# Combination of the experts' rows moved into layer 1's program, ahead of each pass

## What was changed

`moe_combine` is gone. The sixteen gathers are issued by POOL at the start of layer 1's program, ahead of the rows of the position table, into one tensor `c_x` that holds all sixteen tiles. DVE's multiply, add and statistics (`sums`), ACT's roots (`combined_roots`) and DVE's normalisation (`norms`) for the first pass stand ahead of pass 0; those of pass t+1 are put between the steps of pass t. `x3` is neither written nor loaded, and `x2`, the positions and the gate weights stay allocated through layer 1. The loops over passes of TensorE, ACT and DVE, which ran one pass as code and three in a loop of the engine, are written out.

```diff
-def moe_combine(nc, dram, x2, pos, wtop):
-    ...
-def layer1_attention(nc, dram, constants, pool_share):
+def layer1_attention(nc, dram, constants, pool_share, x2, tile_pos, wtop):
...
-        x = two("x", [P, QT, D])
+        x = sb("x", [P, TT, D])
...
         @block.sync
-            def load_x(b, p):
-                ...
             for p in range(2):
-                load_x(p, p)
                 load_c(p, p)
             with sp.Fori(0, PASSES - 1) as t:
-                for p in range(2):
-                    sp.wait_ge(s_x_read[p], t + 1)
-                    load_x(2 * t + 2 + p, p)
                 for p in range(2):
                     store(t, p, (t + 1) * STEPS1 + 4)
                     load_c(2 * t + 2 + p, p)
...
         @block.tensor
                 for p in range(2):
-                    pe.wait_ge(s_x[p], 16 * t + 16)
-                    turn(t, p, 0, x)
+                    pe.wait_ge(s_x[p], t + 1)
+                    turn(t, p, 0, x[:, 4 * t + 2 * p:4 * t + 2 * p + 2])
...
-            one_pass(0, True)
-            with pe.Fori(1, PASSES) as t:
-                one_pass(t, False)
+            for t in range(PASSES):
+                one_pass(t, t == 0)
...
         @block.scalar
+            def combined_roots(t):
+                own = slice(4 * t, 4 * t + 4)
+                act.wait_ge(s_cmv, 4 * t + 4)
+                act.activation(clnv[:, own], cmv[:, own, 1], ACT.Ln, bias=eps[:]).then_inc(s_clnv, 1)
+                act.wait_ge(s_clnv, t + 1)
+                act.activation(crstd[:, own], clnv[:, own], ACT.Exp, scale=-0.5).then_inc(s_crstd, 1)
...
                     act.copy(v[p][:], pm[p][:]).then_inc(s_copied[p], 1)
+                if t + 1 < PASSES:
+                    combined_roots(t + 1)
...
+            act.wait_ge(s_w, 1)
+            combined_roots(0)
...
         @block.vector
+            def sums(t):
+                for i in range(4 * t, 4 * t + 4):
+                    dve.wait_ge(s_got[i], 16)
+                    dve.scalar_tensor_tensor(x[:, i], x[:, i], wtop[:, i:i + 1], x2[:, i], ALU.mult, ALU.add)\
+                        .then_inc(s_sum, 1)
+                for i in range(4 * t, 4 * t + 4):
+                    dve.wait_ge(s_sum, i + 1)
+                    dve.bn_stats(cst[:, i], x[:, i]).then_inc(s_cst, 1)
+                for i in range(4 * t, 4 * t + 4):
+                    dve.wait_ge(s_cst, i + 1)
+                    dve.bn_aggr(cmv[:, i], cst[:, i]).then_inc(s_cmv, 1)
+
+            def norms(t):
+                dve.wait_ge(s_cmv, 4 * t + 4)
+                dve.wait_ge(s_crstd, t + 1)
+                for p in range(2):
+                    for i in range(4 * t + 2 * p, 4 * t + 2 * p + 2):
+                        ins = dve.tensor_scalar(x[:, i], x[:, i], cmv[:, i, 0:1], crstd[:, i:i + 1],
+                                                ALU.subtract, ALU.mult)
+                    ins.then_inc(s_x[p], 1)
...
                     ins.then_inc(s_copied[p], 1)
+                if t + 1 < PASSES:
+                    sums(t + 1)
                 for p in range(2):
                     dve.wait_ge(s_scores[p], t + 1)
                     dve.tensor_reduce(negmax[p][:], ps[p][:], AX.X, ALU.max, negate=True).then_inc(s_max[p], 1)
...
                     chain.link(dve.reciprocal(rinv[p][:], rsum[p][:]))
+                if t + 1 < PASSES:
+                    norms(t + 1)
...
+            sums(0)
+            norms(0)
...
         @block.gpsimd
         def _(pool):
+            for i in range(TT):
+                pool.indirect_dma_start(
+                    out=x[:, i, :], out_offset=None, in_=dram["ys"],
+                    in_offset=bass.IndirectOffsetOnAxis(ap=tile_pos[:, i:i + 1], axis=0)).then_inc(s_got[i], 16)
             pool_share(pool)
...
-            moe_combine(nc, dram, x2, tile_pos[:], wtop[:])
-        layer1_attention(nc, dram, attention, rows.rest)
+            layer1_attention(nc, dram, attention, rows.rest, x2, tile_pos[:], wtop[:])
```

More of the change, by code:

```diff
@@ L1436, in layer1_attention @@
         eps = sb("eps", [P, 1])
-        x = two("x", [P, QT, D])
+        x = sb("x", [P, TT, D])
+        cst = sb("cst", [P, TT, 6])
+        cmv = sb("cmv", [P, TT, 2])
+        clnv = sb("clnv", [P, TT])
+        crstd = sb("crstd", [P, TT])
         xT = two("xT", [P, KT, S])
@@ L1462, in layer1_attention @@
         s_x = sems("x")
+        s_got = [sem(f"got{i}") for i in range(TT)]
+        s_sum = sem("sum")
+        s_cst = sem("cst")
+        s_cmv = sem("cmv")
+        s_clnv = sem("clnv")
+        s_crstd = sem("crstd")
         s_cT = sems("cT")
@@ L1486, in _ @@
         def _(sp):
-            def load_x(b, p):
-                sp.dma_start(x[p][:], dram["x3"][bass.ds(b, 1)].rearrange("b (t p) d -> p (b t) d", p=P))\
-                    .then_inc(s_x[p], 16)
             def load_c(b, p):
@@ L1540, in turn @@
                     for qt in range(QT):
-                        ins = pe.transpose(pm[p][:, k, qt * P:(qt + 1) * P], src[p][:, qt, k * P:(k + 1) * P], ident[:])
+                        ins = pe.transpose(pm[p][:, k, qt * P:(qt + 1) * P], src[:, qt, k * P:(k + 1) * P], ident[:])
                 ins.then_inc(s_step[p], 1)
@@ L1553, in turn_x4 @@
                 pe.wait_ge(s_x4[p], t)
-                turn(t, p, n, x4)
+                turn(t, p, n, x4[p])
             def gates_of(t, p, n):
@@ L1662, in one_pass @@
                         gates_of(t, p, 5)
-            one_pass(0, True)
-            with act.Fori(1, PASSES) as t:
-                one_pass(t, False)
+            act.wait_ge(s_w, 1)
+            combined_roots(0)
+            for t in range(PASSES):
+                one_pass(t, t == 0)
             for p in range(2):
@@ L1723, in one_pass @@
                 for p in range(2):
-                    dve.wait_ge(s_x[p], 16 * t + 16)
+                    dve.wait_ge(s_x[p], t + 1)
                     if not first:
                         dve.wait_ge(s_x4[p], t)
-                    dve.tensor_tensor(y[p][:], x[p][:], bv[:].unsqueeze(1).broadcast_to([P, QT, D]), ALU.add)\
+                    dve.tensor_tensor(y[p][:], x[:, 4 * t + 2 * p:4 * t + 2 * p + 2], bv[:].unsqueeze(1).broadcast_to([P, QT, D]), ALU.add)\
                         .then_inc(s_x_read[p], 1)
@@ L1743, in one_pass @@
                 chain.end()
-            one_pass(0, True)
-            with dve.Fori(1, PASSES) as t:
-                one_pass(t, False)
+            sums(0)
+            norms(0)
+            for t in range(PASSES):
+                one_pass(t, t == 0)
             for p in range(2):
```

## What the kernel has to compute

```python
# layer 0, experts: every token takes one expert
y = jnp.sum(o * top1_mask[..., None], axis=2) * top1_weight
x = _layernorm(x + y)                       # "x3" below
# layer 1, attention, one head of 256
q = x @ Wq.T + bq ; k = x @ Wk.T + bk ; v = x @ Wv.T + bv
q = q * t + rotate_every_two(q) * t ; k = k * t + rotate_every_two(k) * t
probs = jax.nn.softmax(einsum('bsh,bth->bst', q, k) / scale)
x = _layernorm(x + einsum('bst,bth->bsh', probs, v))   # "x4" below
```

## Baseline

| what | value |
|---|---|
| time, median of 3 | 1303.44 us (1302.92 to 1305.17) |
| profiled execution, its own time | 1308.55 us |
| profiled execution, span | 1307.0 us |
| PE busy | 1060.1 us, 81% of the span |
| DVE busy | 654.6 us, 50% |
| ACT busy | 517.7 us, 40% |
| POOL busy | 539.4 us, 41% |
| mean granted TensorE clock | 0.904 |
| combination, first gather to last store issued | 702.0 to 729.5 us of the span |
| layer 1, first transpose | 736.2 us of the span |

### Its profile

One profiled execution on the slowest core, in us unless ns is written; L12 is line 12 of the kernel. 1 busy time (PEld: TensorE's weight loads), 2 busy tenths in 40 slices (PEclk: granted clock), 3 DMA queues, 4 the chain that ended last, 5 costly groups with the idle time before them and its releaser, 6 DMA issues. The chain is left out here.

```text
span 1307.0 us, 26004 instructions
## 1 busy us (share of the span) xinstructions
PE 1060.1 (81%) x9758; PEld 826.0 (63%) x9778; DVE 654.6 (50%) x1430; ACT 517.7 (40%) x1006; POOL 539.4 (41%) x650
## 2 busy tenths in 40 slices
PE   6889999999988752899991487834989996978897
PEld 4665666656655432899991365623878774767786
DVE  3346656655654531221114443335666676896665
ACT  1445555545544321233230131214555554553443
POOL 7766766766777732122214460021432316340000
PEclk8999999999989755899996698976999998999999
DMA  5567567577544427999972453255678875210000
GB/s 174 180 238 271 190 249 273 172 261 266 191 161 152 164 100 267 327 344 398 341 261 73 142 174 127 65 160 168 200 270 283 278 255 200 66 50 17 9 17 25
DMA packets 104698, 247.04 MB, mean 189 GB/s; under 512 B 16576, under 2 KB 54416, under 8 KB 98576
## 3 DMA queue, kind: packets, MB, share of 16 engines
q1 hardware_dynamic: 71488, 129.24, 28.6%
q0 software_dynamic: 33104, 116.33, 26.2%
HBM read 171.98 MB, written 73.53 MB: 188 GB/s over the span
## 5 line engine op out<-in xcount | busy, mean ns | idle before, releaser
L1075 POOL DMA_INDIRECT r_buf<-in_rpe,r_cur x288 | 279.9, 972 | 125.2 <-issue 69.7
L779 DVE TENSOR_REDUCE a_nm<-a_sc 128x4 f32<-128x1024 f32 (+2 forms) x106 | 121.7, 1148 | 127.5 <-PE a_sc L500 124.6
L645 ACT ACTIVATE a_pT<-a_tr 128x1024 f32<-128x1024 f32 (+1 forms) x106 | 102.3, 965 | 132.1 <-PE a_tr L502 132.1
L500 PE MATMUL a_sc<-a_km,a_qm 32*128 32x256 f32 (+2 forms) x968 | 120.2, 372 | 4.1 <-DVE a_nm L779 4.1
L502 PE MATMUL a_tr<-a_qm,a_km 32*128 32x256 f32 (+2 forms) x968 | 118.6, 369 | 2.9 <-ACT a_pT L645 2.9
L500 PEld LDWEIGHTS a_sc<-a_km,a_qm 32*128 32x128 f32 x968 | 77.8, 190 | 42.0 <-issue 35.0
L1290 ACT ACTIVATE e_h<-e_ph,e_b 128x128 f32<-128x128 f32 x184 | 52.6, 368 | 115.2 <-PE e_ph L1249 115.2
L1249 PEld LDWEIGHTS e_ph<-e_xsT,e_w 128*128 128x128 f32 x736 | 87.5, 195 | 2.8 <-DVE e_xsT L1304 1.7
L1249 PE MATMUL e_ph<-e_xsT,e_w 128*128 128x128 f32 x736 | 88.0, 279 | 1.0 <-DVE e_xsT L1304 1.0
L1260 PE MATMUL e_po<-e_w,e_h 128*128 128x256 f32 x368 | 85.7, 388 | 0.0
L2327 PE MATMUL x_banks<-x_ident,x_rows 128*128 128x128 f32 x576 | 75.7, 275 | 12.2 <-DMA x_rows<-pos_rows 9.4
(11 more groups left out here) (337 smaller groups left out, 2137.9 us busy)
## 6 DMA issues: line engine op xcount, KB each, us to landing
pos_rows<-r_buf POOLq DMA_DIRECT2D x72, 512.0 KB
x_rows<-pos_rows SPq DMA_DIRECT2D x72, 512.0 KB, 4.6
e_w<-in_w POOLq DMA_DIRECT2D x23, 1024.0 KB, 6.3
e_w<-in_w SPq DMA_DIRECT2D x23, 1024.0 KB, 8.4
xs_by_expert<-a_zeros SPq DMA_DIRECT2D x32, 608.0 KB
r_buf<-in_rpe,r_cur POOLq DMA_INDIRECT x288
work<-centred SPq DMA_DIRECT2D x8, 528.0 KB, 6.3
xq<-runmax SPq DMA_DIRECT2D x8, 512.0 KB, 6.4
```

Source lines behind the costliest of these rows:

```text
L500: last_s = pe.matmul(out, lhsT, rhs, start=(s[0] == L1), stop=True, skip_group_check=True)
L645: act.activation(pT[n % 4][:, :, 0:width], bank_of("t", at)[:, :, 0:width], ACT.Exp).then_inc(s_exp, 1)
L779: dve.tensor_reduce(dst, src, AX.X, ALU.max, negate=True).then_inc(s_max, 1)
L1075: pool.indirect_dma_start(out=self.buf[i][:, j, :], out_offset=None, in_=self.dram["rpe"], in_offset=bass.IndirectOffsetOnAxis(ap=self.cur ...
```

## A guess before measuring

The prediction took a chain of waits, not an engine's work, as the bound where the change acts; 23.7 + 1.2 + 16.9 - 0.9 = 40.9 us less gave 1262.5 us, range 1255 to 1272.

## Timing with the edit

New time over old: 0.9698, so faster.

The changed kernel took 1262.78 us (median of 4 runs, 1261.31 to 1266.28) against 1303.18 us (1298.98 to 1305.17, 4 runs) for the kernel before on the same chip. The ratio is 0.9698 with a 95% interval of 0.9667 to 0.9730: 40.4 us less by the medians.

A forecast was written before the change was run, and what follows sets the result against it.

The forecast's parts named there:

- The head: Start of layer 1: pass 0 needs only four tiles, so PE's first transpose comes at about 712.5 us, 23.7 us less.
- the second batch's load: Start of layer 1: the second batch's transposes no longer wait 1.16 us for their load of x, counted as 1.2 us.
- The passes: Ahead of passes 1, 2 and 3: PE's waits for x of 3.14, 9.50 and 4.28 us go, 16.9 us less.
- The added work: Combination on DVE within the passes, 5.5 us per pass, just fits its waits; charged 0.3 us for each of three passes.
- The doubt that stores of x4 would keep some of the 9.50 us: Ahead of pass 2: stores of x4 share DMA engines with table rows and hold DVE, perhaps keeping some of the wait.
- The way to slower: The 430 us behind, PE nearly always busy, get a clock a tenth lower: 43 us more, 1307 us; slower 0.02.

## Afterwards

### Why the prediction was right, and where two of its terms were off

The main cause of the 40.4 us is that TensorE no longer waits for rows that it does not need yet, nor for their way through HBM. The stage from the start of the combination to the end of layer 1's attention went from 167.0 to 122.0 us in the traces: 24.7 us from the head and 20.0 us from the passes. The forecast was 1262.5 us, from a sum of 40.9 us; the measurement 1262.78 us, and 1261.88 us on a second chip. That it hit within 0.3 us is in part luck. The gain in the passes was put about 3 us too low and a cost of 0.9 us did not come, some 4 us in all against the traces; but the trace of before that the sum was read from was of a long execution (1308.55 us, where the median is 1303.18), and the two traces differ by 47.8 us where the medians differ by 40.4.

- **The head: 23.7 us from an earlier first transpose and 1.2 us from the second batch's load.** Right: the head, from the start of the combination to layer 1's first projection, is 24.7 us shorter. PE's first transpose moved from 736.23 to 712.45 us, and its idle time ahead of it fell from 45.45 to 22.14 us. Experiments split it, by one trace of each variant. Handing the rows over on chip, the combination still a program of its own, shortens the head from 38.1 to 32.3 us; moving it into layer 1's program, all of it still ahead of pass 0, to 29.7 us; doing only the first four tiles ahead, as the change does, to 13.4 us. So 5.9 us are store and load, 2.6 us the border between programs with the preparation of layer 1's weights behind it, and 16.3 us the twelve tiles that now come later. That last part is the largest single one, and in time it is 14 to 21 us: with all tiles ahead the kernel took 1281.74 us, 0.9834 of before, against 0.9647 to 0.9698 for the change. The gathers and DVE's work fill it about equally: with all tiles ahead POOL issued the sixteenth gather at 722.88 us, 15.3 us after the fourth, and DVE worked 14.3 us for those twelve tiles. The 2.6 us are not seen in the times: with the rows handed over on chip from a program of its own the kernel took 1279.17 us, less than the 1281.74 us, and the runs of each spread over 8 us and more.

- **The passes: the waits of 3.14, 9.50 and 4.28 us, 16.9 us.** The mechanism was right: with the combination left as it was and x alone loaded ahead for all batches, the kernel took 17.3 us less (1289.81 against 1307.15 us), with all three waits gone. The term was too small for what the trace showed: passes 0 to 2 got shorter by 20.0 us. The missing 3 us come mostly from what follows a wait: 1.8 us in the projections and 0.5 us in the transposes behind the wait of 9.50 us. Another 0.6 us is in pass 0's projections (8.20 against 7.59 us), and that part does not last: in a second execution of the changed kernel they took 8.65 us, and passes 0 to 2 were shorter than before by 18.9 us. In the kernel before, the windows behind the wait of 9.50 us read (the window, its length, PE, PEld, DVE, ACT and POOL busy, the granted clock, DMA share and GB/s)

```profile
797.90:799.80 1.90, 1.85 (x9) 1.58 (x9) 0.00 (x0) 0.59 (x1) 0.00 (x0) 0.50 0.05 18
799.70:802.00 2.30, 2.30 (x7) 1.85 (x6) 0.00 (x0) 1.37 (x5) 0.00 (x0) 0.50 0.00 0
802.00:808.80 6.80, 6.80 (x30) 5.85 (x29) 3.87 (x11) 0.00 (x0) 0.00 (x0) 0.90 0.11 39
```

and in the changed kernel the same projections read

```profile
760.90:768.10 7.20, 7.18 (x33) 6.36 (x34) 4.83 (x14) 1.35 (x5) 5.13 (x7) 1.00 0.55 178
```

  The granted clock is 0.50 (1.2 of 2.4 GHz) from the end of the wait to 802 us and 0.90 as a mean behind that, and from the first projection to the first product of v it takes 8.82 instead of 7.01 us. The cause was tested by putting one wait of 8.42 us into the changed kernel: in the trace pass 3 then began 9.8 us later, 1.4 us more than the wait, with the transposes at a granted clock of 0.50. The times show the cost but not its size: 1276.56 against 1261.88 us, four runs each that spread over 7 to 11 us. The Trainium skill, "TensorE: Matmul & The Clock Gate", section "HAM oscillation — how this bites in real kernels", describes this pattern, a wait on a DMA that sends TensorE back to half rate for the next burst; this trace agrees, with 0.50 behind the wait and 1.00 without it.

- **The added work: 0.9 us for three passes.** It cost nothing. The sums and statistics of four tiles need about 3.3 us, less than the 4.1 us assumed from the busy time of the old program: there every tile's three operations followed one another (0.48, 0.43 and 0.18 us, 4.4 us for four tiles), and here four of a kind run back to back (1.67, 1.39 and 0.36 us). DVE's wait for the scores shrank from 4.30 to 1.13 us, and passes 1 and 2 took 24.9 us with the work in them and 24.9 us with all of it taken out to the head.

- **The doubt that stores of x4 would keep some of the 9.50 us.** They did not; the projections of pass 2 begin 1.1 us after the product with v of pass 1 ends, and the transposes between them have no idle time before them. The stores were the reason for the wait, by way of SyncE's program order: x of pass 1 had been read by 780.87 us, but the load was issued only at 795.03 us, behind a wait for stores to land. With no load in that queue nothing on the path stands behind them.

- **The way to slower, a lower granted clock in the stages behind.** It did not come: those 438.8 us took 436.5 us, at a granted clock of 0.94 for 0.93. The case was also weaker than it was put: TensorE is busy for 356 of the 439 us there, not nearly always, and 43 us on top of 1262.5 are 1305.5, not 1307 us.

- **The code written out**, which the forecast gave no weight, has none that can be measured: alone it took 1307.46 against 1307.15 us.

What stays open is how much of the pair of traces is chance. The same stage of the kernel before, with its loops written out, took 164.8 us, and its wait ahead of pass 2 was 5.31 for 9.50 us, so the trace behind the sum held more of waiting than that one: 16.9 us ahead of the passes for 11.5, though only 2.2 us of it show in the length of the stage. The time gained was 40.4 us on one chip and 43.8 us on another, with intervals of the ratio that overlap.

### What to carry to other kernels

When a program computes something for all tiles and the next one needs four at a time, ask for how many its first step really waits; here that was worth 16 of 45 us, more than the way through HBM and the program border together. Look for what stands ahead of a late load in the queue that issues it: the load may be short and its wait long because of another wait before it. And price a wait of TensorE with the slow matmuls behind it, not by its length alone.

### What the runs showed of the hardware

A wait of TensorE of 8.42 us cost 9.8 us, and one of 9.50 us was followed by projections that took 8.82 instead of 7.01 us; the time lost to the lower clock after the wait differed between them. It differs between executions of one and the same stretch, too: behind 22.1 to 22.2 us of idle time at the head of layer 1 the same projections took 7.59, 8.65 and 9.02 us in three traces, at a mean granted clock of 0.92, 0.81 and 0.77. Four small loads of 8 KB, issued one after the other with a wait after each, took 8.4 us, 2.1 us each, with gathers of table rows running beside them. Gathers of 128 rows of 1 KB were issued 1.25 us apart. The 440 us behind the changed part, the same code in all kernels, took 436.0 to 442.2 us from one execution to another, and the stretch ahead of it 696.1 to 704.2 us; that limits what the total time can tell.
